# Pool's gathers of each half iteration wait for the landing of the half before

## The diff under test

In both gather loops Pool waits, before the gathers of the second half, until all gathers of the first half have landed, and before those of the first half (but for iteration 0) until those of the second half of the preceding iteration have landed. The gathers themselves, their buffers and their consumers are unchanged.

```diff
         def pool_gather(self, pool, i, b):
             n, use, t, nt = self.at(i, b)
             after(pool, h_turn, n - 3)
+            if b == 1:
+                pool.wait_ge(h_got[i % 2][0], (use // 2 + 1) * 16 * SUB[0])
+            elif i:
+                pool.wait_ge(h_got[(i - 1) % 2][1], ((use - 1) // 2 + 1) * 16 * SUB[1])
             for j in range(nt):
...
                     n, t, nt = hop_at(i, b)
                     after(pool, wk_turn, n - 3)
+                    if b == 1:
+                        pool.wait_ge(wk_got[i % 2][0], (i // 2 + 1) * 16 * SUB[0])
+                    elif i:
+                        pool.wait_ge(wk_got[(i - 1) % 2][1], ((i - 1) // 2 + 1) * 16 * SUB[1])
                     for k in range(nt):
```

## What the kernel has to compute

```python
h = relu(layernorm(x)); x = x + L0(h, edges, edge_weight)   # 3 GCN convolutions, then a linear layer
h = relu(layernorm(x)); x = x + L1(h, edge_attr)            # mean over in-edges, 2 linear layers with batch norm
h = relu(layernorm(x)); x = x + L2(h, edges)                # 6 steps, as below
h = relu(layernorm(x)); x = x + L3(h, edges)                # GCN convolution, tanh, linear layer
# one step of L2
agg = segment_sum(x[row], col); x = x + relu((agg / deg) @ W_h.T + b_h)
```

## Baseline

| what | value |
|---|---|
| median of 3 runs | 3411.84 us (3409.87 to 3414.16) |
| the profiled execution, its time | 3408.21 us |
| the profiled execution, its span | 3406.5 us |
| granted TensorE clock, mean | 0.866 of full speed |
| busy: PE, DVE, ACT, POOL | 2532.0, 2151.2, 2006.1, 1439.4 us |
| line 1847, gathers of the walks | 686, from 2127.6 to 3297 us |
| line 270, gathers of the hops | 294, from 755.3 to 1303 us |

### One profiled run, no edit

How to read it: one execution, slowest core, us unless ns; L and a number is a source line. 1 busy time by engine, 2 the same in 40 slices (tenths; PEclk the granted TensorE clock), 3 DMA queues, 4 the chain that set the end, 5 groups by cost and what they waited for, 6 DMA issues and landing times. The chain is left out here.

```text
span 3406.5 us, 45838 instructions
## 1 busy us (share of the span) xinstructions
PE 2532.0 (74%) x11055; PEld 1557.1 (46%) x11055; DVE 2151.2 (63%) x7980; ACT 2006.1 (59%) x4381; POOL 1439.4 (42%) x1507
## 2 busy tenths in 40 slices
PE   5776755667767777999999647888888888775740
PEld 2444444445555465444444322545555555443520
DVE  6544655568889764333333466888887888787530
ACT  2566755567677754555555488666667666664400
POOL 4555545545454352000000000756565655544476
PEclk8888877789998888999999768999999999876875
DMA  4665533345566564333334488555455555333221
GB/s 91 169 172 149 164 113 110 105 142 150 166 192 197 170 178 129 136 135 135 135 135 135 152 260 302 171 161 166 153 172 159 170 156 167 121 109 111 82 62 41
DMA packets 528965, 504.90 MB, mean 148 GB/s; under 512 B 58706, under 2 KB 389955, under 8 KB 528616
## 3 DMA queue, kind: packets, MB, share of 16 engines
q1 hardware_dynamic: 477388, 415.73, 37.9%
q0 software_dynamic: 47184, 85.73, 10.0%
q10 hardware_dynamic: 4172, 0.99, 0.1%
HBM read 246.45 MB, written 260.27 MB: 149 GB/s over the span
## 5 line engine op out<-in xcount | busy, mean ns | idle before, releaser
L1847 POOL DMA_INDIRECT h_G<-step_tab,row_i x294 | 284.6, 968 | 396.9 <-issue 201.5
L1847 POOL DMA_INDIRECT h_M<-step_tab,row_i x294 | 285.6, 972 | 177.2 <-PE h_P L1952 97.4
L1567 DVE TENSOR_SCALAR b_Y<-b_BP,col 128x512 f32<-128x512 f32 x148 | 109.9, 743 | 354.3 <-PE b_BP L1521 354.3
L804 PE MATMUL a_PA<-a_H,w 128*128 128x512 f32 x504 | 265.8, 656 | 67.3 <-ACT a_H L968 61.6
L1549 ACT ACTIVATE b_Z<-b_BQ,bn 128x512 f32<-128x512 f32 x148 | 115.0, 777 | 257.3 <-PE b_BQ L1513 257.0
L1521 PE MATMUL b_BP<-b_Z,w 128*128 128x512 f32 x592 | 266.3, 592 | 0.0
L1609 POOL TENSOR_TENSOR b_d<-b_d,neghalf 128x1 f32<-128x1 f32 x1 | 0.6, 565 | 592.3 <-DVE b_d L1600 592.3
L2193 DVE TENSOR_TENSOR_SCAN h_T<-keep,h_T,h_P 128x512 f32<-128x512 bf16 x196 | 223.2, 1139 | 13.5 <-PE h_P L1952 4.6
L270 POOL DMA_INDIRECT h_G<-msg_tab,row_i x147 | 143.2, 974 | 199.5 <-issue 132.1
L239 ACT ACTIVATE a_NR<-a_XR,a_ln_nm,a_ln_rs 128x128 f32<-128x128 f32 x392 | 155.9, 485 | 107.8 <-DVE a_ln_nm L222 107.8
L208 ACT ACTIVATE l_ln_sd<-l_ln_mv,lneps 128x8 f32<-128x8 f32 (+1 forms) x136 | 40.9, 301 | 299.2 <-DVE l_ln_mv L2157 256.1
(11 more groups left out here) (384 smaller groups left out, 6548.0 us busy)
## 6 DMA issues: line engine op xcount, KB each, us to landing
b_HI<-hin_tab SPq DMA_DIRECT2D x148, 256.0 KB, 2.8
y_tab<-b_Y SPq DMA_DIRECT2D x148, 256.0 KB, 2.0
l_Y<-y_tab SPq DMA_DIRECT2D x148, 256.0 KB, 3.9
l_X<-x_tab SPq DMA_DIRECT2D x148, 256.0 KB, 4.2
x_tab<-a_X SPq DMA_DIRECT2D x112, 256.0 KB
hin_tab<-a_HI SPq DMA_DIRECT2D x112, 256.0 KB, 3.1
a_XR<-in_x SPq DMA_DIRECT2D x97, 256.0 KB, 4.3
out_rows<-l_O SPq DMA_DIRECT2D x97, 256.0 KB, 2.7
```

The costliest lines, as they stand in the source:

```text
L804: nc.tensor.matmul(PA[b][:, 0:nt * P], w[:, :], h[b][:, 0:nt, :].rearrange("p t d -> p (t d)"), start=True, stop=True).then_inc(done, 1)
L1567: nc.vector.tensor_scalar(Y[b][:, :], BP[b][:, :], col[:, C_B12:C_B12 + 1], None, ALU.add).then_inc(b_y, 1)
L1847: pool.indirect_dma_start(out=GR_[i % 2][b][:, k, :], out_offset=None, in_=table[:, :], in_offset=bass.IndirectOffsetOnAxis(ap=row_i[:, t ...
```

## Expected

The prediction took Pool to be close to the bound where the change acts and to set the pace after it. Hop waits of 176 us and walk waits of 412 us, less absorbed 112 and 136, leave 340: 3750 us, range 3600 to 3930.

## On the chip

The edit cost 11.4% of the run time.

| | before | after |
|---|---|---|
| median | 3413.0 us (3407.5 to 3418.7, 8 runs) | 3803.27 us (3793.33 to 3809.56, 8 runs) |
| ratio | 1 | 1.1142 (95% interval 1.1124 to 1.1160) |
| profiled execution, time and span | 3408.21 and 3406.5 us | 3811.66 and 3809.9 us |
| granted TensorE clock, mean | 0.866 | 0.822 |

The kernel became 390 us slower, near the forecast of 3750 us and inside its range. The page of the kernel after: span, busy time by engine, granted clock in 40 slices, then the two groups of walk gathers (busy, mean ns, idle before them and what ended most of it).

A forecast was written before the change was run, and what follows sets the result against it.

The forecast's parts named there:

- Pool becomes the pace setter: Walk slots: 17.6 us of gathers plus four waits of 2.1 us make 26 us, over the 19.2 us period; consumers idle.
- the price of a wait: Each half in hops and walks: median landing of 3.3 us at line 731 starts its gather about 2.1 us later.
- The old waits absorb part: Existing waits for TensorE's buffers absorb at most 112 us in the hops and 136 us in the walks.
- the sum: Hops 84 x 2.1 = 176 us, walks 196 x 2.1 = 412 us; after absorption 64 + 276 = 340 us.
- The other side: Fewer gathers in flight relieve other transfers, slots shorten by half a microsecond: about 3385 us; chance of faster 0.03.
- The clock: Rival raised for the experiments: TensorE's lower clock is what costs; no time forecast of its own, no chance given.

## Review

### Why the prediction was right, and where its size was off

**The cause.** The main cause of the 390 us is that Pool's program stands still for the landing of each half's gathers, 2.5 us beyond the ordinary spacing, in a loop where Pool's gathers left 1.6 us free in the 19.2 us of two iterations. With the waits kept but asking for the half before the preceding one, which has landed by then, the kernel took 3410.76 us against 3407.74 us, no difference. With no such wait and Pool filling buffers for about 2 us in its place, it took 3693.67 us, and each microsecond of delay lengthened a step of the walks by 0.94 us, where one of the change's own waits does by 0.95 us.

**Pool becomes the pace setter.** The prediction said that 14 gathers at 1.25 us fill 17.6 us of a 19.2 us period, and that four waits would make 26 us. The mechanism was right: the slot after measured 28.0 us in the mean of 24, and TensorE's matmuls waited 243.1 us for walk rows (1.7 us before). The slot itself was forecast 2 us too short, by the price of a wait below.

**The old waits absorb part.** The prediction let the 248 us that Pool had spent waiting for TensorE's buffers pay for the new waits. They did: steps of the walks with 46.9 us of such waits grew by 8.3 us, those with about 10 us by 52 to 55 us. With the wait on the second half alone, 161 us were lost and not half of 390: the waits put down to TensorE fell from 247.9 to 69.5 us, so the first delays fell into that slack.

**The price of a wait: the term that was mis-sized.** The prediction took 2.1 us a half, a median landing of 3.3 us in an earlier stage less the spacing of 1.25 us. Here the landing and TensorE waits of Pool sum to 755.5 us in 266 waits; less the 0.30 us that any two gathers lie apart, that is 2.54 us each and 676 us together. Against 73 waits and 226 us before, by the same count, Pool lost 450 us, where the prediction had 588 - 248 = 340 us. Two errors partly cancelled in it. The last gather of a half lands a little sooner than assumed, 3.1 us after its issue in the mean of the 165 halves whose landing the trace holds (2.6 us in the median). But Pool starts again only 0.74 us after the recorded landing, a stretch that the prediction had put at nothing: 3.1 + 0.74 - 1.25 = 2.6 us. The other way, the prediction counted all 280 halves, and those that open a hop or a walk have no landing to sit out.

**What was not in the sum.** The span grew by 403 us. The stretches in which gathers are issued grew by 466 us, of which the waits make 450 us, but the changeovers to the next step shrank by 62 us in eight: from the last gather of a walk to the first of the next, for example, 24.3 us became 19.5 us. The likely reason, not tried, is that the consumers were no longer behind Pool when its last rows came. So the waits cost 110 us more than the prediction said, and over half of that was hidden by a saving that it did not have: that 3803 us came so near to 3750 us is partly luck.

**The other side.** The prediction's way to a gain was that gathers in flight hinder other transfers, and that fewer of them would shorten the slots. No run shows that. The run that waited for the half before the preceding one does not test it, since the rows it waited for had nearly always landed, so it hardly bounded anything. With the change, one load of the dense stream (`l_Y`) landed 3.5 us after issue in the median, 3.9 us before; whether fewer gathers in flight or the slower pace did that stays open, and a slot that Pool's waits had stretched could not show a gain by it.

**The clock.** The granted clock fell from 0.94 to 0.81 in a step of the walks, between the levels of 1.2 and 2.4 GHz, while TensorE idled for rows. The Trainium skill, "TensorE: Matmul & The Clock Gate", Part 1, says that the throttled state is the default and activity releases it; the trace agrees in so far as the clock came back to 0.862 when the idling went. How much of the 390 us the lower clock adds was not tried by itself. The trace leaves it little room. Pool's waits set the slot, and of the 37 of 185 in the walks that the view puts down to TensorE, 36 ended 0.74 us after a recorded landing, just as the landing waits did: it was not a slower TensorE that Pool waited for. The changeovers between steps, where a slower TensorE could show, became shorter.

### What to carry to other kernels

A wait for the landing of one's own last DMA costs the issuing engine nearly the whole flight time, even where the transfers are short: here 2.5 us for each wait. Before adding one, compare the engine's issue time with the period of the loop: here 1.6 us was left in 19.2 us, and four waits of 2.5 us could not fit. If the number of transfers in flight must be bounded, wait one group further back: that cost nothing here, where the awaited rows had nearly always landed.

### What the runs showed that was not expected

A gather's row on Pool lasts 0.95 us, and its landing is recorded 2.4 us after its issue at the least. But a gather that waited for it does not start at the landing: at 152 of the 155 landing waits for which the trace holds the landing, it starts 0.74 us later, where a gather behind Pool's own fill and semaphore starts after 0.27 us, and one whose awaited rows had long landed after 0.30 us. Which part of the path takes these 0.74 us was not tried. The Trainium skill, "DMA: Bandwidth & Descriptors", Anatomy of one DMA — SWDGE (gpsimd) path, puts most of the fixed time of about 2 us at the receipt for the last byte, ahead of the semaphore; by its fit a gather of 64 KB would take an estimated 2.15 us. The landings recorded here are longer, 2.4 us at the least and 2.5 us in the median.
